# Four-layer graph network, last of 32 graphs: ScalarE takes all eight copies of the transposed weights, and the closing sequences of four engines are laid out anew

### What does this kernel compute?

```python
# L2: the layer "b"
m = embs @ map_w.T + map_b
sem = m.reshape(b, s, h, dk).transpose(0, 2, 1, 3)
norm = jnp.maximum(jnp.linalg.norm(sem, axis=-1, keepdims=True), COS_EPS)
n = sem / norm
cos = jnp.einsum('bhsd,bhtd->bhst', n, n)
...
cos_adj = (cos > THRESHOLD).astype(embs.dtype)
...
p_attn = jax.nn.softmax(scores, axis=-1) * keep
adj = cos_adj * p_attn
...
Ax = jnp.einsum('hbst,hbtd->hbsd', adj_h, sem_h)
AxW = Ax @ gcn_W.T
denom = adj_h.sum(-1, keepdims=True) + 1.0
out = jax.nn.relu(AxW / denom)
...
# all four
x = _layernorm(x + _L0_gnn_ref(x, adj, ...), axis=-1)
x = _layernorm(x + _L1_gnn_ref(x, adj, ...), axis=-1)
x = _layernorm(x + _L2_gnn_ref(x, adj, ...), axis=-1)
x = _layernorm(x + _L3_gnn_ref(x, adj, ...), axis=-1)
```

### What was edited?

In the last graph all eight copies of b's transposed weights are made by ScalarE; the odd heads' still raise the semaphore that VectorE raised. ScalarE makes them in the order 1, 3, 2, 0, 5, 6, 4, 7, after all eight exponentials. ScalarE's slot of the plain attention now takes any probs stage, though the lists give it only 0 and 2, as before. All four draining lists are new: the same stages otherwise, in another order, which differs in many neighbouring pairs. The loop and the filling are untouched. Near the end of the lists:

```diff
     "PE": [
...
-        ("g_gate", 0), ("d_q", 1), ("d_k", 1), ("d_v", 1), ("d_scores_0", 1), ("d_scores_1", 1), ("b_x_t", 0),
-        ("b_m", 0), ("b_k", 0), ("d_probs_0", 1), ("d_probs_1", 1), ("d_probs_2", 1), ("b_q", 0), ("d_probs_3", 1),
-        ("d_values_0", 1), ("d_values_1", 1), ("b_sem", 0), ("b_unit_t", 0), ("d_out", 1), ("b_scores_0", 0),
-        ("b_scores_1", 0), ("b_cos_0", 0), ("b_cos_1", 0), ("b_transpose_0", 0), ("b_transpose_1", 0),
...
+        ("g_ha_3_0", 0), ("g_hf", 0), ("g_ha_t", 0), ("g_gate_x", 0), ("d_x_t", 1), ("g_gate", 0), ("d_k", 1),
+        ("d_q", 1), ("d_v", 1), ("d_scores_0", 1), ("b_x_t", 0), ("d_scores_1", 1), ("b_m", 0), ("b_q", 0),
+        ("b_k", 0), ("d_probs_0", 1), ("d_probs_1", 1), ("d_probs_2", 1), ("d_probs_3", 1), ("d_values_0", 1),
+        ("d_values_1", 1), ("b_sem", 0), ("b_unit_t", 0), ("d_out", 1), ("b_scores_0", 0), ("b_scores_1", 0),
+        ("b_cos_0", 0), ("b_transpose_0", 0), ("b_cos_1", 0), ("b_transpose_1", 0), ("b_transpose_2", 0),
...
     "ACT": [
...
-        ("d_exps_3", 1), ("d_probs_0", 1), ("b_k", 0), ("d_probs_2", 1), ("d_o_copy", 1), ("b_unit_t", 0), ("b_q", 0),
-        ("b_exps_0", 0), ("b_exps_1", 0), ("b_exps_2", 0), ("b_exps_3", 0), ("b_exps_4", 0), ("b_exps_5", 0),
-        ("b_exps_6", 0), ("b_copy_0", 0), ("b_exps_7", 0), ("b_copy_2", 0), ("b_copy_4", 0), ("b_copy_6", 0),
...
+        ("d_exps_2", 1), ("d_exps_3", 1), ("d_probs_0", 1), ("b_q", 0), ("d_probs_2", 1), ("d_o_copy", 1), ("b_k", 0),
+        ("b_unit_t", 0), ("b_exps_0", 0), ("b_exps_1", 0), ("b_exps_2", 0), ("b_exps_3", 0), ("b_exps_4", 0),
+        ("b_exps_5", 0), ("b_exps_6", 0), ("b_exps_7", 0), ("b_copy_1", 0), ("b_copy_3", 0), ("b_copy_2", 0),
+        ("b_copy_0", 0), ("b_copy_5", 0), ("b_copy_6", 0), ("b_copy_4", 0), ("b_copy_7", 0), ("b_relu_0", 0),
...
     "DVE": [
...
-        ("d_x_t", 1), ("g_gate", 0), ("g_mix", 0), ("g_sum", 0), ("g_stats", 0), ("d_v", 1), ("d_mask_0", 1),
-        ("g_norm_out", 0), ("d_mask_1", 1), ("d_mask_2", 1), ("b_x_t", 0), ("d_mask_3", 1), ("d_norm_p_0", 1),
...
-        ("b_cut_6", 0), ("b_copy_1", 0), ("b_cut_7", 0), ("b_copy_3", 0), ("d_norm_out", 1), ("b_copy_5", 0),
-        ("b_copy_7", 0), ("b_factors", 0), ("b_scale", 0), ("b_sum", 0), ("b_stats", 0), ("b_norm_out", 0),
...
+        ("g_stats", 0), ("d_v", 1), ("g_norm_out", 0), ("d_mask_0", 1), ("d_mask_1", 1), ("b_x_t", 0),
+        ("d_mask_2", 1), ("d_mask_3", 1), ("d_norm_p_0", 1), ("b_m", 0), ("d_norm_p_1", 1), ("b_square", 0),
...
+        ("b_cut_3", 0), ("b_cut_4", 0), ("b_cut_5", 0), ("b_cut_6", 0), ("b_cut_7", 0), ("b_factors", 0),
+        ("d_norm_out", 1), ("b_scale", 0), ("b_sum", 0), ("b_stats", 0), ("b_norm_out", 0), ("d_x_t", 0), ("d_v", 0),
...
-        act.activation(L.pt[:, h, :, :], view(B[h]), ACT.Copy).then_inc(L.p_t_act.sem, 1)
+        act.activation(L.pt[:, h, :, :], view(B[h]), ACT.Copy).then_inc((L.p_t_dve if h % 2 else L.p_t_act).sem, 1)
...
-        elif what in ("probs_0", "probs_2"):
+        elif what.startswith("probs_"):
             probs(g, int(what[6:]))
...
-                act.activation(R.at[h // QUAD][:, h % QUAD, :, :], view(R.quad_banks[h // QUAD][h % QUAD]), ACT.Copy).then_inc(S.a_t_act.sem, 1)
+                act.activation(R.at[h // QUAD][:, h % QUAD, :, :], view(R.quad_banks[h // QUAD][h % QUAD]), ACT.Copy)\
+                    .then_inc((S.a_t_dve if h % 2 else S.a_t_act).sem, 1)
...
-                elif stage in ("b_copy_0", "b_copy_2", "b_copy_4", "b_copy_6"):
+                elif stage.startswith("b_copy_"):
                     copy_t(g, int(stage[7:]))
```

More of the change, by code:

```diff
@@ L194 @@
     "PE": [
-        ("b_m", 2), ("b_q", 2), ("b_k", 2), ("g_x_t", 1), ("b_sem", 2), ("g_wh_0", 1), ("g_z_0", 1), ("g_wh_1", 1),
+        ("b_m", 2), ("b_k", 2), ("b_q", 2), ("g_x_t", 1), ("b_sem", 2), ("g_wh_0", 1), ("g_z_0", 1), ("g_wh_1", 1),
         ("b_unit_t", 2), ("g_z_1", 1), ("b_scores_0", 2), ("g_s_0", 1), ("g_z_2", 1), ("g_s_1", 1), ("b_cos_0", 2),
[5 rows of a table removed]
-        ("g_hf", 1), ("g_ha_t", 1), ("g_gate_x", 1), ("d_x_t", 2), ("g_gate", 1), ("d_q", 2), ("d_k", 2), ("d_v", 2),
[3 rows of a table removed]
-        ("a_values_1", 0), ("d_out", 2), ("a_out", 0), ("b_m", 1), ("b_q", 1), ("b_k", 1), ("g_x_t", 0), ("b_sem", 1),
[6 rows of a table removed]
@@ L213 @@
-        ("b_out", 1), ("g_ha_3_1", 0), ("g_ha_1_0", 0), ("g_ha_3_0", 0), ("g_ha_t", 0), ("g_gate_x", 0), ("d_x_t", 1),
-        ("g_gate", 0), ("d_q", 1), ("d_k", 1), ("d_v", 1), ("d_scores_0", 1), ("d_scores_1", 1), ("b_x_t", 0),
[7 rows of a table removed]
[5 rows of a table added]
+        ("g_ha_3_0", 1), ("g_hf", 1), ("g_ha_t", 1), ("g_gate_x", 1), ("d_x_t", 2), ("g_gate", 1), ("d_q", 2),
+        ("d_k", 2), ("d_v", 2), ("d_scores_0", 2), ("d_scores_1", 2), ("a_q", 0), ("a_k", 0), ("a_v", 0),
+        ("d_probs_0", 2), ("a_scores_0", 0), ("d_probs_1", 2), ("d_probs_2", 2), ("a_scores_1", 0), ("d_probs_3", 2),
@@ new lines @@
+        ("b_x_t", 1), ("d_values_0", 2), ("d_values_1", 2), ("a_probs_0", 0), ("a_probs_1", 0), ("a_probs_2", 0),
+        ("a_probs_3", 0), ("a_values_0", 0), ("a_values_1", 0), ("d_out", 2), ("a_out", 0), ("b_m", 1), ("b_k", 1),
+        ("b_q", 1), ("g_x_t", 0), ("b_sem", 1), ("g_z_0", 0), ("g_wh_0", 0), ("b_unit_t", 1), ("g_z_1", 0),
[6 rows of a table added]
+        ("g_ha_3_0", 0), ("g_hf", 0), ("g_ha_t", 0), ("g_gate_x", 0), ("d_x_t", 1), ("g_gate", 0), ("d_k", 1),
+        ("d_q", 1), ("d_v", 1), ("d_scores_0", 1), ("b_x_t", 0), ("d_scores_1", 1), ("b_m", 0), ("b_q", 0),
[4 rows of a table added]
@@ L222 @@
+        ("b_values_0", 0), ("b_values_1", 0), ("b_out", 0), ("d_x_t", 0), ("d_q", 0), ("d_k", 0), ("d_v", 0),
+        ("d_scores_0", 0), ("d_scores_1", 0), ("d_probs_0", 0), ("d_probs_1", 0), ("d_probs_2", 0), ("d_probs_3", 0),
+        ("d_values_0", 0), ("d_values_1", 0), ("d_out", 0),
     ],
     "ACT": [
[3 rows of a table removed]
-        ("g_p_3", 2), ("b_relu_1", 3), ("g_ha", 2), ("g_ha_t", 2), ("a_x_t", 1), ("d_x_t", 3), ("g_gate", 2),
[3 rows of a table removed]
-        ("b_q", 2), ("g_x_t", 1), ("b_k", 2), ("g_z_0", 1), ("b_unit_t", 2), ("g_z_1", 1), ("g_wh_0", 1),
[4 rows of a table removed]
@@ L236 @@
-        ("b_copy_6", 2), ("a_x_t", 0), ("g_p_3", 1), ("b_relu_1", 2), ("g_ha", 1), ("g_ha_t", 1), ("d_x_t", 2),
-        ("g_gate", 1), ("d_q", 2), ("d_k", 2), ("d_exps_0", 2), ("d_exps_1", 2), ("d_exps_2", 2), ("a_q", 0),
-        ("a_k", 0), ("d_exps_3", 2), ("d_probs_0", 2), ("d_probs_2", 2), ("a_exps_0", 0), ("a_exps_1", 0),
-        ("a_exps_2", 0), ("a_exps_3", 0), ("a_probs_0", 0), ("b_x_t", 1), ("d_o_copy", 2), ("a_probs_2", 0),
-        ("a_o_copy", 0), ("g_x_t", 0), ("g_z_0", 0), ("b_q", 1), ("b_unit_t", 1), ("b_k", 1), ("g_z_1", 0),
[5 rows of a table removed]
@@ L246 @@
-        ("g_gate", 0), ("d_q", 1), ("d_k", 1), ("d_exps_0", 1), ("b_x_t", 0), ("d_exps_1", 1), ("d_exps_2", 1),
-        ("d_exps_3", 1), ("d_probs_0", 1), ("b_k", 0), ("d_probs_2", 1), ("d_o_copy", 1), ("b_unit_t", 0), ("b_q", 0),
[4 rows of a table removed]
[3 rows of a table added]
+        ("a_x_t", 1), ("g_p_3", 2), ("b_relu_1", 3), ("g_ha", 2), ("g_ha_t", 2), ("d_x_t", 3), ("g_gate", 2),
[3 rows of a table added]
+        ("g_x_t", 1), ("g_z_0", 1), ("b_k", 2), ("b_q", 2), ("b_unit_t", 2), ("g_z_1", 1), ("g_wh_0", 1),
[4 rows of a table added]
+        ("b_copy_6", 2), ("g_p_3", 1), ("b_relu_1", 2), ("g_ha", 1), ("a_x_t", 0), ("g_ha_t", 1), ("d_x_t", 2),
@@ new lines @@
+        ("g_gate", 1), ("d_q", 2), ("d_k", 2), ("d_exps_0", 2), ("d_exps_1", 2), ("a_q", 0), ("d_exps_2", 2),
+        ("a_k", 0), ("d_exps_3", 2), ("d_probs_0", 2), ("d_probs_2", 2), ("a_exps_0", 0), ("a_exps_1", 0),
+        ("a_exps_2", 0), ("a_exps_3", 0), ("d_o_copy", 2), ("b_x_t", 1), ("a_probs_0", 0), ("a_probs_2", 0),
+        ("a_o_copy", 0), ("g_x_t", 0), ("b_k", 1), ("g_z_0", 0), ("b_q", 1), ("b_unit_t", 1), ("g_z_1", 0),
[5 rows of a table added]
+        ("d_x_t", 1), ("g_gate", 0), ("d_k", 1), ("d_q", 1), ("b_x_t", 0), ("d_exps_0", 1), ("d_exps_1", 1),
[6 rows of a table added]
@@ L252 @@
     ],
     "DVE": [
[1 row of a table removed]
[1 row of a table added]
         ("g_wh_3", 2), ("b_mask_4", 3), ("b_mask_5", 3), ("b_mask_6", 3), ("b_mask_7", 3), ("g_p_1", 2),
[1 row of a table removed]
-        ("b_copy_5", 3), ("b_factors", 3), ("g_p_3", 2), ("b_scale", 3), ("b_sum", 3), ("b_stats", 3),
[1 row of a table added]
+        ("b_copy_7", 3), ("b_factors", 3), ("g_p_3", 2), ("b_scale", 3), ("b_sum", 3), ("b_stats", 3),
         ("b_norm_out", 3), ("g_ha_t", 2), ("g_diff", 2), ("d_x_t", 3), ("a_x_t", 1), ("g_gate", 2), ("g_mix", 2),
@@ L261 @@
         ("a_mask_1", 1), ("a_mask_2", 1), ("a_mask_3", 1), ("d_probs_3", 3), ("a_norm_p_0", 1), ("a_norm_p_1", 1),
-        ("a_probs_1", 1), ("a_probs_3", 1), ("d_o_copy", 3), ("b_x_t", 2), ("a_o_copy", 1), ("d_sum", 3),
```

(45 more changed lines are left out.)

### What did one profiled run look like?

One profiled execution on the slowest core, in us unless ns is written; L12 is line 12 of the kernel. 1 busy time (PEld: TensorE's weight loads), 2 busy tenths in 40 slices (PEclk: granted clock), 3 DMA queues, 4 the chain that ended last, 5 costly groups with the idle time before them and its releaser, 6 DMA issues.

```text
span 2606.3 us, 62634 instructions
## 1 busy us (share of the span) xinstructions
PE 2537.0 (97%) x21649; PEld 2259.9 (87%) x21649; DVE 1965.8 (75%) x6629; ACT 1389.6 (53%) x3893; POOL 918.4 (35%) x987
## 2 busy tenths in 40 slices
PE   8999999999999999999999999999999999999996
PEld 7888888898888898888898888898888898888885
DVE  3467777777777777777777777777777777877776
ACT  2355555645555655555655555655554555554653
POOL 2243333343333343323343323343323344323331
PEclk8999999999999999999999999999999999999998
DMA  5000000000000000000000000000000000000000
GB/s 147 5 9 17 14 16 2 15 15 15 13 15 2 15 15 15 15 13 2 15 15 15 15 13 2 15 15 15 15 13 2 15 15 15 15 13 3 16 6 9
DMA packets 61897, 40.37 MB, mean 15 GB/s; under 512 B 30480, under 2 KB 61456, under 8 KB 61840
## 3 DMA queue, kind: packets, MB, share of 16 engines
q1 hardware_dynamic: 61840, 39.62, 5.2%
HBM read 31.22 MB, written 8.39 MB: 15 GB/s over the span
## 4 chain that ended last, share of the span: by engine, by line
PE 84%; DVE 7%; ACT 5%; issue 2%; POOL 1%; DMA 0%; ACTq 0%; DVEq 0%; SPq 0%; POOLq 0%
PE bank L469 21%; PE bank L471 19%; PE bank L470 19%; PE bank L1438 4%; ACT arena L601 4%; PE bank L526 4%; PE bank L535 3%; PE bank L458 3%; PE bank L546 3%; PE bank L1428 3%; PE bank L1418 2%; PE bank L1449 2%; DVE b L1805 1%; DVE arena_r L637 1%; PE bank L958 1%
## 5 line engine op out<-in xcount | busy, mean ns | idle before, releaser
L400 POOL TENSOR_SCALAR l_ve<-l_mv 128x2 f32<-128x2 f32 x128 | 28.5, 223 | 1047.6 <-DVE l_mv L385 1045.4
L469 PE MATMUL bank<-arena_r 128*128 128x256 f32 x1024 | 308.3, 301 | 0.1
L471 PE MATMUL bank<-arena_r 128*128 128x256 f32 x1024 | 289.6, 283 | 0.0
L470 PE MATMUL bank<-arena_r 128*128 128x256 f32 x1024 | 289.1, 282 | 0.0
L1594 ACT ACTIVATE b<-b,s_sh 128x256 f32<-128x256 f32 x496 | 246.9, 502 | 36.4 <-DVE s_sh L642 36.4
L1869 POOL TENSOR_TENSOR arena_r<-a,arena_r 128x512 fp32r<-128x512 f32 x128 | 165.7, 1295 | 219.8 <-ACT arena_r L1530 217.6
L1864 POOL TENSOR_TENSOR arena_r<-a,arena_r 128x512 fp32r<-128x512 f32 x128 | 168.4, 1316 | 184.3 <-ACT arena_r L1536 181.9
L469 PEld LDWEIGHTS bank<-arena_r 128*128 128x128 f32 x1024 | 195.0, 190 | 39.9 <-issue 39.3
L1760 DVE SCALAR_TENSOR_TENSOR b<-bank,b 128x256 f32<-128x256 f32 x496 | 182.7, 419 | 36.6 <-ACT b L1594 24.7
L470 PEld LDWEIGHTS bank<-arena_r 128*128 128x128 f32 x1024 | 195.3, 191 | 0.0
L471 PEld LDWEIGHTS bank<-arena_r 128*128 128x128 f32 x1024 | 194.7, 190 | 0.0
(11 more groups left out here) (300 smaller groups left out, 9014.2 us busy)
## 6 DMA issues: line engine op xcount, KB each, us to landing
x_t_in<-in_x_t SPq DMA_DIRECT2D x32, 256.0 KB, 2.9
x_in<-in_x SPq DMA_DIRECT2D x32, 256.0 KB, 3.0
out<-x SPq DMA_DIRECT2D x32, 256.0 KB, 2.1
adj_a<-in_adj SPq DMA_DIRECT2D x32, 64.0 KB, 2.8
adj_t_in<-in_adj_t SPq DMA_DIRECT2D x32, 64.0 KB, 2.1
adj_b<-in_adj SPq DMA_DIRECT2D x32, 64.0 KB, 1.8
a<-in_L_gnn_W SPq DMA_DIRECT2D x4, 256.0 KB, 3.4
arena<-in_L_gnn_attn SPq DMA_DIRECT2D x4, 256.0 KB, 5.0
```

Of the source, the lines that this page charges most:

```text
L469: pe.matmul(out, w[0], x[0], start=first, stop=False)
L470: pe.matmul(out, w[0], x[1], start=False, stop=False)
L471: return pe.matmul(out, w[1], x[0], start=False, stop=last)
```

### How long did it take before?

| what | before |
|---|---|
| median of 3 runs | 2613.22 us (2611.3 to 2613.49) |
| profiled execution's own time | 2608.1 us |
| its span in the trace | 2606.3 us |
| busy PE, DVE, ACT, POOL | 97%, 75%, 53%, 35% of the span |
| granted TensorE clock, mean | 0.989 |

### Faster or slower?

The edit hardly moved the run time (-0.21%).

| what | before | after |
|---|---|---|
| median of 10 runs | 2612.53 us (2607.61 to 2614.64) | 2605.51 us (2603.39 to 2608.35) |
| ratio, 95% interval | | 0.9979 (0.9970 to 0.9988) |
| profiled execution's own time | 2608.1 us | 2607.72 us |
| its span in the trace | 2606.3 us | 2605.9 us |
| store of graph 27 issued at | 2331.09 us | 2335.38 us |

What follows compares the result with a forecast made beforehand. It took TensorE as the bound up to about 2551 us, then the last graph's own chain. Terms 0 + 0.3 + 0.5 = 0.8 us less than the median 2613.2 gave 2612.4 us, range 2608.6 to 2615.2 us.

Steps and rivals of the forecast that it cites:

- the reordered pairs ahead of the last graph's layer b: Other swapped stages in some 270 us of the drain: put at zero, with a spread of 2 us either way.
- Nearly full: Up to about 2551 us TensorE is kept busy, 28.03 of 31 us before the tail; only small idle gaps can change.
- freeing VectorE of four copies: In the last graph's tail: worth next to nothing in itself, as ScalarE's eighth copy (0.60 us) still waits for the last transpose.
- only what follows the last transpose was to count: Last graph's layer b: the 32 transposes run without a gap, so the copies do not pace them.
- the transposes' 5.08 us: Last graph's 32 transposes after the second cosine product: 5.08 us at half the granted clock, about 0.16 us each.
- the 0.64 us for a head: Four transposes taken off the slow row, as transpose 0 runs while TensorE would wait for the last mask; 0.3 us granted.
- The tail's 0.3 us: Gain granted in the last graph's tail for the earlier transpose 0, out of 0.64 us, as ScalarE's eight copies are nearly back to back.
- The earlier layer norm's 0.5 us: Ahead of the tail: the last graph's earlier layer norm output and earlier turn start layer b some 0.5 us sooner.
- The feared late stage on TensorE: A swapped pair puts a TensorE stage before a late input, for three or four graphs, 1.5 to 2 us each: about 2619 us.

### Why was the prediction wrong?

The prediction was 2612.4 us, 0.8 us less than before, in a range of 2608.6 to 2615.2 us, most likely within 0.2%. Measured were 2605.51 us, faster by 0.21% (0.12% to 0.30%), which is below the range.

- **The step that failed: the reordered pairs ahead of the last graph's layer b were put at zero, with a spread of 2 us.** They carry the gain, 4.7 us: TensorE waits that much less for other engines ahead of the last graph's layer b. With the new order kept and only the last graph's copies given back to VectorE, the kernel took 2605.22 us (ratio to before 0.9977, 0.9967 to 0.9986). The drain, from the last store in the loop to the end, was 270.5 us as in the changed kernel; before it was 275.2 us. With only the last graph's tail changed the drain was 275.2 us again. TensorE's waits ahead of the tail sum to 7.4 us before and 2.7 us after. "Nearly full" had been read from a busy share of 28 in 31 us, and that row itself holds 3 us of idle time; the list of TensorE's waits over the whole drain would have shown 7.4 us to be had, with ten lines to look at.
- **What was behind part of those waits was not looked for.** VectorE operations with two SBUF inputs took 1.07 to 1.77 us instead of 0.69 us while GpSimd was at work, and three of TensorE's waits, of 1.10, 0.41 and 0.83 us, hung on them: with GpSimd's whole new list alone two of these were gone and the third was 0.23 us, 2.1 of the 7.4 us. A single mask on GpSimd shows the mechanism: with one mask moved forward on GpSimd and VectorE's list as it was, two operations of 1.19 and 1.07 us went to 0.69 us, and the wait of 1.10 us was gone. But this alone did not shorten the drain (275.6 us).
- **The cause is GpSimd's order together with that of the other three engines.** GpSimd's new list alone removed 2.1 us of TensorE's waits and made it wait 1.89 us for GpSimd itself; the drain was 275.7 us. The other three new lists alone removed 4.1 us and brought 4.4 us of new waits, 2.5 of them for GpSimd's products; the drain was 277.1 us. With all four the waits are 4.7 us shorter.
- **That freeing VectorE of four copies is worth next to nothing was right.** The kernel with the copies put back was no slower. The argument for it was only half right: only what follows the last transpose was to count, with ScalarE's eighth copy waiting for that transpose. Once transpose 0 stands ahead of the second cosine product, the transposes end sooner and seven copies stand on the chain back to back, 3.54 us; the last transpose ends 1.8 us before they do, and TensorE waits 0.97 us for them. And the transposes' 5.08 us were not all at half clock: it was 0.50 in the 2 us from 2564 and 1.00 from 2567 us on, so 0.16 us each, and the 0.64 us for a head, are means over both levels.
- **The tail's 0.3 us was too small for layer b and too large for the end.** With the tail alone changed, layer b ended 1.0 us sooner and the last layer took all of it back, 0.65 us in matmuls at a granted clock of 0.70 instead of 0.74. From layer b's statistics to the end, all three kernels with the new tail took 33.3 to 33.5 us and all five with the old one 32.5 to 32.8 us.
- **The earlier layer norm's 0.5 us was of the right size where it acts, and not where it was summed.** Pulled forward alone it cut a wait from 1.41 to 0.35 us and brought the last graph's first mask 0.7 us sooner; then the first cosine product ran at half clock, 2.09 us instead of 1.15 us, and the drain was 275.6 us.
- **The feared late stage on TensorE did not come** in the changed kernel; with GpSimd's old list it did, as waits of 1.6 and 0.9 us for GpSimd's products, and with GpSimd's new list alone as one of 1.89 us.

What stays open: each drain is one trace. Behind the last graph's first mask the granted clock moves the end by about 1 us: 51.4 us before and 52.5 us with the layer norm pulled forward, with the same lists there. What makes the clock fall in one kernel and not in the other isn't shown. So differences of 1 us between drains decide nothing, and the 0.04 us between the drain before and the drain with only the tail changed is no measure of the copies' worth; the runs of that kernel allow anything from nothing to 0.2%. Which of the swapped pairs on TensorE, VectorE and ScalarE need which on GpSimd was not taken apart.

### What carries over to other kernels?

In a kernel of fixed instruction lists, add up the waits of the bounding engine over the whole stretch that is laid out anew, not its busy share in one window, and look behind each wait for operations of unusual length: the engine named may itself have been held by a third. Judge an order only with all engines' lists in place; here one engine's new list left the drain 0.5 us longer and the other three's 1.8 us longer, where all four made it 4.7 us shorter. To compare two traces of a change that acts late, count from the last event that the change can't touch.

### What did the runs show of the hardware?

- A VectorE operation with two SBUF inputs that starts under a GpSimd operation of two inputs ends 0.54 to 0.55 us behind that operation's end, unless its own 0.69 us last longer: 1.77, 1.48 and 1.74 us. It goes the other way round too: GpSimd's product of 1.29 us took 1.71 us where it began 0.14 us behind such a VectorE operation. Under the same kind of GpSimd operation the cut, with one input in PSUM and one in SBUF, took its usual 0.42 us (2499.09, 2499.43 and 2499.78 us before, GpSimd busy from 2498.91 to 2500.21 us). Under a GpSimd mask, of one input, the VectorE operation took its usual 0.69 us where it began 0.47 and 0.63 us behind the mask's start, and 1.07 and 1.09 us where it began 0.09 and 0.07 us behind it.
- TensorE's granted clock doesn't follow from the kernel's waits alone. After the same two waits, 0.72 and 1.41 us, three kernels kept 1.00 and a fourth fell to 0.76 over the next 7 us; that took back more than the 1.1 us that the latter had won. Behind the same wait of 2.70 us the first cosine product took 1.15 to 1.24 us in five kernels and 2.09 us in three. The Trainium skill, page "TensorE: Matmul & The Clock Gate", Part 1, says that the throttled state is the default and activity releases it. The drain agrees: in all eight traces the clock is below 1.00 only in its last 70 us, where TensorE has its long waits. The start-up does not agree by this profile: before, TensorE is busy without a gap from 40 us on, and yet the clock falls at 58 us.

```profile
56.00:58.00 2.00, 2.00 (x20) 2.00 (x21) 1.07 (x9) 1.17 (x5) 0.00 (x0) 1.00 0.02 4
58.00:60.00 2.00, 2.00 (x12) 2.00 (x12) 1.99 (x8) 0.41 (x1) 0.00 (x0) 0.53 0.00 0
```

- The start-up, the same code in all kernels, moved the store of graph 27 between 2329.7 and 2335.4 us from one execution to the next, and in the two traces compared the later one had the lower clock in the first 100 us (0.85 against 0.88).
